# A six-phase transformer stack on one core: the expert layers' items placed by one table of slots, and one score bank and one maximum bank a slot

**Profile.** The page is one execution under the profiler, slowest core; times in us unless marked ns, Lnnn a source line. Parts: engine busy times, 40 slices in busy tenths (PEclk is TensorE's granted clock), DMA queues, the critical chain, the costliest instruction groups (busy, mean ns, idle before and its releaser), DMA issues.

```text
span 1683.4 us, 30060 instructions
## 1 busy us (share of the span) xinstructions
PE 1175.8 (70%) x10624; PEld 775.6 (46%) x10624; DVE 972.4 (58%) x3088; ACT 798.0 (47%) x1817; POOL 689.8 (41%) x679
## 2 busy tenths in 40 slices
PE   3688887887246788778887537664567888788753
PEld 3466665655112355555555424442233565455543
DVE  5345556555266767777734258844566677776331
ACT  3444445424115566667664212231455666666632
POOL 4223333336311244445434357651113355543452
PEclk9778889877558799999888858875687998999877
DMA  7000000000122243334322200003214244332233
GB/s 232 1 2 1 1 2 2 2 1 1 60 79 80 69 131 117 110 122 127 98 73 84 77 11 1 0 2 102 68 59 137 93 125 135 110 112 66 74 103 100
DMA packets 116332, 116.62 MB, mean 69 GB/s; under 512 B 9288, under 2 KB 100040, under 8 KB 116040
## 3 DMA queue, kind: packets, MB, share of 16 engines
q1 hardware_dynamic: 105184, 77.99, 15.0%
q0 software_dynamic: 11008, 36.81, 6.7%
HBM read 73.01 MB, written 42.15 MB: 68 GB/s over the span
## 4 chain that ended last, share of the span: by engine, by line
PE 39%; DVE 20%; issue 14%; POOL 11%; ACT 10%; DMA 4%; SPq 2%; ACTq 0%; POOLq 0%; DVEq 0%
DVE NM L1988 6%; PE bank L1435 5%; PE bank L1398 4%; PE bank L1464 4%; PE bank L1412 3%; PE bank L1451 3%; POOL scr_x L779 2%; PE bank L1173 2%; ACT HB L1013 2%; POOL YG L787 2%; PE bank L1231 2%; POOL rs L682 2%; PE bank L1202 1%; ACT ZN L1080 1%; DMA XD<-scr_x 1%
## 5 line engine op out<-in xcount | busy, mean ns | idle before, releaser
L1988 DVE TENSOR_REDUCE NM<-bank 128x2 f32<-128x512 f32 x512 | 345.8, 686 | 250.9 <-PE bank L1464 248.1
L1037 ACT ACTIVATE PBS<-bank 128x512 f32<-128x512 f32 x512 | 287.5, 599 | 293.7 <-PE bank L1451 293.4
L682 POOL TENSOR_TENSOR rs<-ve,half 128x4 f32<-128x4 f32 x88 | 90.4, 1027 | 472.9 <-DVE ve L1896 335.1
L1464 PE MATMUL bank<-KS,QS 48*128 48x256 bf16 x1024 | 115.6, 309 | 133.8 <-DVE NM L1988 106.7
L1435 PE MATMUL bank<-PBS,V 128*32 128x256 f32 x2048 | 161.6, 440 | 2.4 <-ACT PBS L1037 2.4
L1451 PE MATMUL bank<-QS,KS 50*128 50x256 bf16 x1024 | 109.0, 295 | 58.2 <-ACT PBS L1037 28.2
L1464 PEld LDWEIGHTS bank<-KS,QS 48*128 48x128 bf16 x1024 | 43.2, 101 | 185.3 <-DVE NM L1988 153.2
L779 POOL DMA_INDIRECT scr_x<-XS,POS x64 | 63.7, 996 | 103.1 <-DVE POS L1955 84.2
L1451 PEld LDWEIGHTS bank<-QS,KS 50*128 50x128 bf16 x1024 | 30.4, 96 | 151.8 <-issue 90.8
L910 ACT ACTIVATE DB<-bank 128x512 f32<-128x512 f32 x64 | 38.5, 602 | 128.3 <-PE bank L1187 128.1
L1398 PE MATMUL bank<-XT,W 128*128 128x128 f32 x512 | 79.6, 303 | 26.0 <-ACT HB L1013 25.7
(11 more groups left out here) (304 smaller groups left out, 2755.3 us busy)
## 6 DMA issues: line engine op xcount, KB each, us to landing
QS<-scr_q SPq DMA_DIRECT2D x64, 192.0 KB
KS<-scr_k SPq DMA_DIRECT2D x64, 192.0 KB
XD<-scr_x SPq DMA_DIRECT2D x16, 448.0 KB, 4.0
scr_q<-PQ SPq DMA_DIRECT2D x32, 192.0 KB, 2.2
scr_k<-PQ SPq DMA_DIRECT2D x32, 192.0 KB, 2.2
scr_q<-PQ SPq DMA_DIRECT2D x32, 128.0 KB, 2.1
scr_k<-PQ SPq DMA_DIRECT2D x32, 128.0 KB, 2.1
scr_y<-YB SPq DMA_DIRECT2D x16, 256.0 KB, 2.3
```

Of the source, the lines that this page charges most:

```text
L682: pool.tensor_tensor(rs_[:, :], ve_[:, :], half[:, 0:ve_.shape[1]], ALU.pow).then_inc(rstd_sem, 1)
L1037: act.activation(PB[i % PB_SLOTS][:, :, :], bank[1 + i % 2][:, :].rearrange("p (k t) -> p k t", k=2), ACT.Exp).then_inc(A.e, 1)
L1464: last = pe.matmul(bank[3 + a][:, u * T:(u + 1) * T], QS[par][r, b, g + u, qt * P:(qt + 1) * P], KS[par][r, b, g + u, :], start=True, stop ...
L1988: dve.tensor_reduce(NM[:, 2 * b + qt, h:h + 3:2], bank[3 + i % 2][:, :].rearrange("p (u t) -> p u t", u=2), AX_X, ALU.max, negate=True).th ...
```

**Timings so far.**

| what | value |
|---|---|
| median of 3 runs | 1692.45 us (1686.68 to 1696.88) |
| the profiled execution's own time | 1685.42 us, its span 1683.4 us |
| busy share: PE, DVE, ACT, POOL | 70%, 58%, 47%, 41% |
| expert layer 1, first step to last | about 460 to 960 us |
| attention | about 960 to 1140 us |
| expert layer 2 | about 1140 to 1684 us |

**Reference program.**

```python
x = x + 0.5 * L0_ffn(layernorm(x))
x = x + L0_attn(layernorm(x))            # gated linear attention
x = x + 0.5 * L0_ffn(layernorm(x))
x = x + 0.5 * L1_ffn(layernorm(x))       # expert layer
x = x + L1_attn(layernorm(x))            # one head, softmax over 256 keys
x = x + 0.5 * L1_ffn(layernorm(x))       # expert layer again

def L1_ffn(src):                         # 16 heads of 8 channels, 4 experts, 512 hidden
    q, k, v = (heads(src @ W + b) for W, b in ((Wq, bq), (Wk, bk), (Wv, bv)))
    probs = softmax(einsum('bqhd,bkhd->bhqk', q, k) * 8 ** -0.5)
    attn = einsum('bhqk,bkhd->bqhd', probs, v).reshape(B, T, 128) @ Wo + bo
    x = _layer_norm(src + attn, ln1_g, ln1_b)
    expert_idx = remainder(floor((x @ router_w + router_b)[..., 0]), 4)
    for e in range(4):
        y = relu(x @ W1[e] + b1[e]) @ W2[e] + b2[e]
        ff_out = ff_out + where(expert_idx == e, y, 0)
    return _layer_norm(x + ff_out, ln2_g, ln2_b)
```

**Change tried.** Every item of a step gets its slot from one table, which all engines read. Scores and maxima are made one slot at a time: slot i writes one score bank and one maximum bank, and waits for the read of the slot two before; the maxima take the other row group (64 x (1 - s % 2)). The second matmul group of an expert block (`down`) gets slots of its own. ScalarE writes the leading bf16 part with a second activation from the same bank, so VectorE's two copies go and GpSimd's first subtraction waits for ScalarE. The choice of expert has five slots and fewer small operations. The attention phase is unrolled and cut into pieces with slots; it starts at the same two places in the last steps of the expert layer, shares other banks, and its buffers lie elsewhere. The ffn and linear phases keep their code.

```diff
+AT = {"x_stats": 0, "x_moments": 0, "max1": 3, "div2": 6, "div3": 7, "z": 12, "z_stats": 13, "z_moments": 13, "q_mid":
+      11, "k_mid": 15, "acc": 14, "acc_stats": 17, "acc_moments": 17, "max0": 17, "take0": 24, "div0": 21, "div1": 24,
+      "x_add": 29, "take1": 30, "key": (21, 24, 25, 27, 28), "place": (30, 31, 31, 33), "m1T": 0, "turn2": 6, "turn3":
+      8, "x_turn": 7, "q": 9, "anT": 9, "k": 11, "wo": 12, "v": 13, "xd0": 14, "xd1": 14, "up": (15, 17, 19, 21, 23,
+      25, 27), "down": (18, 20, 21, 24, 27, 28, 30), "m0T": 17, "turn0": 19, "turn1": 24, "ranks": 30, "y": (4, 5),
+      "yt": 7, "qev": 9, "kev": 12, "anc": 9, "vev": 12, "zn": (17, 18), "en": (21, 22), "xt0": 13, "xt1": 14, "relu":
+      (15, 17, 19, 21, 23, 25, 27), "x_rstd": 0, "scatter": 2, "gather": 2, "v1": 4, "weights": 7, "rest1": (6, 14),
+      "z_rstd": 14, "rest2": (16, 17), "acc_rstd": 19, "xs": 20, "eg": 20, "yr": 28}
+
+
+TAIL = dict(AT)
+
+
+def placed(slot):
+
+    return sum(k for k, at in zip((2, 2, 2, 3), slot["place"]) if at < SLOTS_H)
...
-                        for kt in range(2):
-                            for a in range(2):
-                                r = slice(64 * a, 64 * a + KROWS)
-                                last = pe.matmul(bank[1 + a][:, kt * T:(kt + 1) * T],
-                                                 KS[1 - par][r, b, s // 2, kt * P:(kt + 1) * P],
-                                                 QS[1 - par][r, b, s // 2, :], start=True, stop=True)
-                        last.then_inc(A.s, 2)
                     if mx:
-                        qt, g = s // 8, s % 8 // 2 * 2
-                        if later(c * 32 + i):
-                            pe.wait_ge(A.red, c * 32 + i)
+                        if later(c * 32 + (i - 1)):
+                            pe.wait_ge(A.red, c * 32 + (i - 1))
                         if s == 0:
                             pe.wait_ge((A.qkl0, A.qkl1)[b], c * 64 + 64)
-                        for u in range(2):
-                            for a in range(2):
-                                r = slice(64 * a, 64 * a + SLOTS * D1)
-                                last = pe.matmul(bank[3 + a][:, u * T:(u + 1) * T],
-                                                 QS[par][r, b, g + u, qt * P:(qt + 1) * P],
-                                                 KS[par][r, b, g + u, :], start=True, stop=True)
-                        last.then_inc(A.mx, 2)
+                    for k in range(2):
+                        if att:
+                            r = slice(64 * (s % 2), 64 * (s % 2) + KROWS)
+                            last_s = pe.matmul(bank[1 + s % 2][:, k * T:(k + 1) * T],
+                                               KS[1 - par][r, b, s // 2, k * P:(k + 1) * P],
+                                               QS[1 - par][r, b, s // 2, :], start=True, stop=True)
+                        if mx:
+                            qt, g, a = s // 8, s % 8 // 2 * 2, 1 - s % 2
+                            r = slice(64 * a, 64 * a + SLOTS * D1)
+                            last_m = pe.matmul(bank[3 + s % 2][:, k * T:(k + 1) * T],
+                                               QS[par][r, b, g + k, qt * P:(qt + 1) * P],
+                                               KS[par][r, b, g + k, :], start=True, stop=True)
+                    if att:
+                        last_s.then_inc(A.s, 1)
+                    if mx:
+                        last_m.then_inc(A.mx, 1)
...
-                        if exp and first_slot(0) <= i <= first_slot(BLOCKS) and i % 2:
-                            block = (i - first_slot(0)) // 2
-                            if block < BLOCKS:
-                                up(n - 3, block)
-                            if block > 0:
-                                down(n - 3, block - 1)
-                        if mx and i == 19:
+                        if exp and i in slot["up"]:
+                            up(n - 3, slot["up"].index(i))
+                        if exp and i in slot["down"]:
+                            down(n - 3, slot["down"].index(i))
...
+                            act.activation(PQ[0][:, 0, :], ahead(n)[1][:, :], ACT.Identity, bias=wt("bq")[:, 0:1],
+                                           scale=float(D1) ** -0.5)
                             act.activation(qk32[0][:, :], ahead(n)[1][:, :], ACT.Identity, bias=wt("bq")[:, 0:1],
...
-                            pool.wait_ge(A.hi, c * 2 + (3 + h))
...
+                                pool.wait_ge((A.qev, A.kev)[h], c + 2)
...
-                    if i == 22:
+                    if i == 0:
                         dve.wait_ge(A.x1, c + 1)
                         dve.tensor_tensor(KP[:, :, :], XS[par][:, :, :], row4("rw"), ALU.mult).then_inc(E.keyed, 1)
-                    if i == 23:
+                    if i == 1:
                         dve.wait_ge(E.keyed, c + 1)
                         link(dve.tensor_reduce(key[0][:, :], KP[:, :, :], AX_X, ALU.add))
-                    if i == 24:
-                        link(dve.tensor_scalar(key[0][:, :], key[0][:, :], row("rb")[:, 0:1], None, ALU.add))
-                        link(dve.tensor_copy(kint[:, :], key[0][:, :]))
-                    if i == 25:
-                        link(dve.tensor_copy(key[1][:, :], kint[:, :]))
-                        link(dve.tensor_tensor(key[2][:, :], key[1][:, :], key[0][:, :], ALU.is_gt))
-                    if i == 26:
-                        link(dve.tensor_tensor(key[1][:, :], key[1][:, :], key[2][:, :], ALU.subtract))
-                        link(dve.tensor_copy(kint[:, :], key[1][:, :]))
-                    if i == 27:
+                    if i == 2:
+                        link(dve.tensor_scalar(kint[:, :], key[0][:, :], row("rb")[:, 0:1], None, ALU.add))
+                        link(dve.scalar_tensor_tensor(out=key[1][:, :], in0=key[0][:, :], scalar=row("rb")[:, 0:1],
+                                                      in1=kint[:, :], op0=ALU.add, op1=ALU.is_lt))
+                    if i == 3:
+                        link(dve.tensor_tensor(kint[:, :], kint[:, :], key[1][:, :], ALU.subtract))
                         link(dve.tensor_scalar(kint[:, :], kint[:, :], EXPERTS - 1, None, ALU.bitwise_and))
-                        link(dve.tensor_copy(key[2][:, :], kint[:, :]))
-                        dve.tensor_tensor(hot[:, 0:TP, :], over(key[2][:, :].unsqueeze(2), [P, TP, EXPERTS]),
+                    if i == 4:
+                        dve.tensor_tensor(hot[:, 0:TP, :], over(kint[:, :].unsqueeze(2), [P, TP, EXPERTS]),
...
-                            qt, a, g = s // 8, s % 2, s % 8 // 2 * 2
+                            qt, a, g = s // 8, 1 - s % 2, s % 8 // 2 * 2
                             dve.wait_ge(A.mx, c * 32 + (i + 1))
                             h = 2 * g + a
                             dve.tensor_reduce(NM[:, 2 * b + qt, h:h + 3:2],
                                               bank[3 + i % 2][:, :].rearrange("p (u t) -> p u t", u=2), AX_X,
...
-                        if pre and i == 10:
-                            dve.wait_ge(A.qev, c + 2)
-                            if later(c * 192 + 192):
-                                dve.wait_ge(A.scr, c * 192 + 192)
-                            dve.tensor_copy(PQ[0][:, 0, :], qk32[0][:, :]).then_inc(A.hi, 1)
...
+ATTN = {
+    92: ((0, "pre"), (0, "scale"), (0, "turn"), (0, "raw")),
+    104: ((1, "pre"), (1, "scale"), (0, "norm"), (0, "yx"), (1, "turn"), (1, "raw"), (0, "kq")),
+    128: ((2, "pre"), (2, "scale"), (1, "norm"), (1, "yx"), (0, "max"), (2, "turn"), (0, "exp"), (2, "raw"), (0,
+        "main"), (1, "kq")),
...
+    135: ((7, "max"), (7, "exp"), (7, "main")),
+}
+EXPERTS_AT = 135
...
-        LEADS = {"linear": {(PAIRS, i): i - 2 for i in range(PAIRS - 1)},
-                 "experts": {(PAIRS + 2, 28): -2, (PAIRS + 3, 8): -1}}
+        LEADS = {(PAIRS, i): i - 2 for i in range(PAIRS - 1)}
...
-        kqT = [z[:, :, :].rearrange("p t c -> p (t c)") for z in (ZN, ZG)]
+        kqT = [PBS[:, N * i:N * i + N] for i in (3, 4)]
```

More of the change, by code:

```diff
@@ L514, in experts_steps @@
             for n in range(start, PAIRS + 4):
-                step(n, n % 2, *stages(n), between if n > PAIRS + 1 else nothing)
+                step(n, n % 2, *stages(n), between if n >= PAIRS else nothing)
         def short_step(step, n):
@@ L537, in run_phases, with early_ffn, early_attn @@
                 follower = phases[after[0]](*after[1:]) if after else None
[L538 to L542, removed]
+                def early_ffn(n, i):
+                    if (n, i) in LEADS:
+                        short_step(follower, LEADS[n, i])
+                def early_attn(n, i):
+                    for q, piece in ATTN.get((n - PAIRS) * SLOTS_H + i, ()):
+                        follower(q, q % 2, piece)
                 def start_next():
@@ L548, in run_phases @@
                 if name == "linear":
```

(53 more changed lines are left out.)

431 lines of the change are left out of this document (248 added, 183 removed).

**Outcome.** New time over old: 0.9702, so faster.

The changed kernel takes 1640.84 us (median of 10 runs, 1631.23 to 1655.15) against 1692.29 us for the one before, run beside it: ratio 0.9702, 95% interval 0.9666 to 0.9738. The predicted time was 1598 us with a range of 1550 to 1645, so the time lies 4 us inside the range's upper end, and 51 us of the 94 us forecast came. The profiled execution has a span of 1634.8 us, 48.6 us less than before.

A forecast was written before the change was run, and what follows sets the result against it. The prediction took TensorE to set the pace in the expert layers once bank waits shrank, and VectorE to limit the attention. Its sum was 1692 - 70 - 20 - 4, about 1598 us, range 1550 to 1645.

The forecast's parts named there:

- the 94 us forecast: Whole kernel: 70 us from fourteen steps, 20 from the layers' first steps, 4 from draining steps, off 1692 us.
- its risks: Expert layers: new places make in-order engines wait for one another inside a step, 3 us a step, 42 us in all.
- the 20 us of the first steps: First step of each expert layer, where only maxima run: double banks take about 10 us off each.
- Step 1 of the prediction: Expert layers: VectorE and ScalarE wait for TensorE's scores, TensorE for freed banks; filling one bank during reads shrinks these waits.
- Step 2: Expert layers: TensorE sets the pace with 1.33 us of work a slot; at 90% busy, slot 1.47 us, step 47 us.
- The sum: Expert layers, n = 1 to 7, twice: steps go from 52 to 47 us, giving 14 x 5 = 70 us.
- Step 3: Expert layers: VectorE loses about 5 us a step (two copies, small choice operations), falling from 1.21 to some 1.05 us a slot.
- Step 4: First step of each layer: 29 maxima took 40 us, VectorE waited 17.6; double banks save about 10 us each.
- Step 5: Draining steps of the expert layers: shorter chains take off a few microseconds, 4 us in the sum.
- Step 6: Attention: order of operations and starting places stay, VectorE remains its limit; no change in time expected.
- The strongest opposite case: Waits at new places (42 us) and attention's shared bank (7 us on 8 items) use up the gain: about 1700 us; slower: 0.04.

**Why the prediction was right in sign and range, with half the forecast gain.**

**The main cause.** The kernel gained 51 us, most of it by the new places of the items in the step: with all items of the changed kernel (1641 us) at their old places it takes 1671 us. The steps of both expert layers are 60 us shorter, and the new places lose 11 us in the draining steps, after the last item's softmax; with the old places from step n = 8 on alone the kernel takes 1623 us. VectorE's lighter load and the single banks have a part too: putting VectorE's work back gives 1656 us, the pairs of banks back 1659. These effects overlap, so they do not add: the single banks alone, in the old kernel, took it from 1689 to 1674 us. Of the places, putting back the experts' alone gives 1642 us and all the others 1656.

A full step is one in which every stage has an item (n = 4 to 6 of the steps -1 to 11). All of them hold the same 428 recorded matmuls. TensorE was idle 9.4 to 10.9 us in each before, 7.9 to 10.3 us in the changed kernel with all old places, 6.2 to 6.3 us with all but the experts' places old, and 4.3 to 5.5 us with the change. The clock is not what differs: at a granted clock of 0.90 to 0.91 over the step it lasted 52.6 to 54.3 us with the old places and 50.9 to 51.0 with the new, at 0.97 it lasted 52.6 and 49.2 to 49.3.

**The range held in part by luck.** The time is 4 us inside it. The forecast put 70 us on the banks in the steps n = 1 to 7, and 53.6 came there, of which 37 are lost again with all items at their old places; the prediction had the places only among its risks. Meanwhile the 20 us of the first steps hardly came, and the draining steps went the other way.

**Step 1 of the prediction: a ping-pong of pairs of banks fills the full step, and single banks remove it. This failed.** The waits that it read were real: VectorE 64 us and ScalarE 69 us out of 250. But with the new banks alone in the old kernel the full steps stayed at 54.2 us (53.0 to 54.8 before), and with the pairs put back in the new kernel they stayed at 49.2 to 49.7 (49.2 to 51.0 with the change). Two waits of consumers were read as a cause, when TensorE had holes at given places of the step. In the old kernel these windows over one full step (694 to 748 us) show where (us, busy us and instructions of PE, PEld, DVE, ACT, POOL; granted clock, share of the DMA engines, GB/s):

```profile
694.00:700.00 6.00, 3.34 (x38) 1.40 (x38) 5.52 (x28) 3.14 (x7) 1.22 (x2) 0.98 0.43 146
700.00:706.00 6.00, 4.60 (x33) 2.06 (x34) 3.12 (x8) 2.61 (x8) 4.31 (x5) 0.50 0.20 64
706.00:712.00 6.00, 5.36 (x44) 2.78 (x44) 3.72 (x8) 4.32 (x10) 4.90 (x6) 0.96 0.45 129
712.00:718.00 6.00, 6.00 (x64) 4.51 (x62) 4.98 (x11) 4.76 (x10) 5.25 (x5) 1.00 0.64 204
718.00:724.00 6.00, 4.45 (x51) 2.96 (x50) 4.86 (x15) 3.57 (x12) 3.93 (x4) 1.00 0.23 92
724.00:730.00 6.00, 4.72 (x46) 4.02 (x48) 4.68 (x17) 5.67 (x17) 3.03 (x4) 1.00 0.72 214
730.00:736.00 6.00, 5.36 (x60) 4.10 (x60) 3.82 (x7) 4.92 (x14) 2.51 (x3) 1.00 0.36 109
736.00:742.00 6.00, 5.30 (x57) 3.94 (x56) 5.37 (x14) 3.88 (x12) 1.95 (x2) 1.00 0.22 80
742.00:748.00 6.00, 3.90 (x52) 2.32 (x51) 4.49 (x11) 3.04 (x6) 0.00 (x0) 1.00 0.20 56
```

and in the changed kernel (683 to 732 us):

```profile
683.00:689.00 6.00, 2.62 (x34) 1.06 (x34) 5.68 (x28) 2.84 (x6) 1.60 (x3) 1.00 0.38 119
689.00:695.00 6.00, 5.80 (x48) 2.59 (x44) 4.17 (x9) 4.60 (x10) 4.57 (x5) 0.72 0.30 96
695.00:701.00 6.00, 6.00 (x53) 3.13 (x52) 3.04 (x7) 5.35 (x11) 5.25 (x5) 1.00 0.42 122
701.00:707.00 6.00, 5.16 (x54) 3.47 (x51) 5.92 (x17) 4.42 (x12) 5.07 (x5) 1.00 0.61 178
707.00:713.00 6.00, 5.31 (x55) 3.48 (x52) 5.89 (x20) 5.21 (x15) 3.97 (x7) 1.00 0.58 204
713.00:719.00 6.00, 6.00 (x65) 4.48 (x63) 2.89 (x6) 4.38 (x13) 2.35 (x2) 1.00 0.61 180
719.00:725.00 6.00, 6.00 (x64) 4.25 (x60) 4.77 (x10) 5.18 (x15) 3.77 (x3) 1.00 0.40 129
725.00:732.00 7.00, 6.88 (x75) 5.06 (x73) 4.97 (x12) 4.66 (x11) 0.00 (x0) 1.00 0.15 48
```

Before, TensorE idles in eight windows out of nine, above all in the second half (6.3 us out of 30 from 718 on), where the experts, the choice and the divisions of several items meet. After, TensorE is full from 713 us on (0.1 us idle in 19), and the hole is at the step's beginning, where VectorE is busy 5.7 us out of 6 with the placing of tokens and statistics while TensorE is busy 2.6. The change did not remove this hole (2.7 us idle from 694 to 700 us before, 3.4 us from 683 to 689 us after). It is the places that filled the rest: in the second half of every full step TensorE is idle 4.3 us with the changed kernel's items at their old places, 1.1 to 1.6 us with either half of the places old, and 0.3 to 1.0 us with all new.

**Step 2: TensorE sets the pace, its work stays 1.33 us a slot, it reaches 90% busy, so a slot takes 1.47 us. The share was right and the work was not.** TensorE reached 90.5%, but a slot took 49.2 / 32 = 1.54 us, which is 1.39 us of busy time. Part of this is the single banks at the new places: in full steps of the same granted clock (0.93) the same matmuls keep TensorE busy 43.2 us with the pairs put back and 44.9 us with single banks, and the step is 49.2 to 49.7 us long in both. At the old places the two hardly differ (44.7 to 44.9 us with pairs and 44.9 to 45.2 with single banks, at 0.91). Why is not shown. So at the new places the single banks turned idle time of the full step into busy time and did not shorten it. In the two full steps that were granted 0.90 TensorE was busy 46.4 and 46.5 us, and they took 50.9 and 51.0 us.

The sum had two more faults. It took every step of n = 1 to 7 as 52 us long and 5 us shorter after. The fourteen steps took 50.0 us on average before (41.4 us in n = 1, 54.8 in the longest), so steps of 47 us would have given about 41 us; they took 46.1 us after, and 53.6 came. In the six full steps, the ones that the sum was made from, 3.9 us each came for the 5 forecast, and 30 us came from the lighter eight. And the shares of 1400 to 1520 us were not the same within a point: VectorE had 72.9% against 74.4 and ScalarE 64.8% against 67.1, which changes nothing in the sum.

The Trainium skill, page "TensorE: Matmul & The Clock Gate", section "Why this matters for your kernels", says that small matmuls in distinct row groups run at the same time, starting within 4 ns of each other. The trace agrees: a softmax score and a maximum score, now in different row groups, start 4 ns apart at 700.85 us and again at 700.97.

**Step 3: the relief of VectorE, 5 us a step, was left as margin, since TensorE would set the pace. This failed too, and its size was wrong.** With this work put back alone the kernel took 1656.4 us, 16 us more. But VectorE's busy time in a full step changed by 2.0 us, not 5: each of the two copies, priced like the 0.69 us maximum, took 0.54 us on average in the old kernel (0.42 to 0.75, six of them from 640 to 800 us), and the choice's small operations saved less than the rest of the 5. In the step n = 2 VectorE's busy time grew by 0.7 us and the step by 4.5, with the granted clock at 0.68 in place of 0.78. So it is not VectorE's load alone that counts. The copies also stand at the head of the next item's chain, since GpSimd subtracts only after them, and the changed kernel had taken VectorE out of it; load, chain and clock were not told apart, and the copies and the choice were put back together.

**Step 4: single banks take 10 us off the first step of each layer, 20 us in all. 2.7 us came.** The prediction read 29 maxima in 40 us, but the first 8 us of that window had none of them: the 32 of the step started within 33.8 us. They did get faster and start within 26.5 us now. But the step is not over then, and it was not before either: in layer 1 of the old kernel TensorE ended it with a wait of 5.3 us for the reload of the maxima. With the change TensorE waits 11.2 us for that reload in layer 2, and when the reload was issued ahead of the loads of the next item, TensorE waited 8.6 us for the next item's keys instead. So the first step is at least as long as the chain of the next item (statistics, projection, bf16 parts, store, reload), about 36 to 38 us, and the wait for TensorE that was read there sat beside it.

**Step 5: the draining steps get a little shorter, 4 us. They got 11 us longer,** and with the old slots from n = 8 on the whole 11 us and about 2 us more come back. After n = 8 the slots hold no maxima and no softmax, so what a slot fixes there is the order. In the new order second matmul groups of the last blocks stand behind a first group that waits for an eviction, and the last item's seven evictions take 18.0 us instead of 14.8 (0.9 of these 3.2 us under a granted clock of 1.2 GHz at the start). That is half of the 6.1 us between the two kernels' ends of layer 2; what the other 2.9 us, and the 6.8 us of the stretch with the attention, are made of was not traced, and in this run the places of all items were the old ones, not the experts' alone.

**Step 6: the attention keeps its time, although two matmul groups share a bank. This held:** with the old slots in the draining steps the stretch with the attention takes 256.6 us against 258.8 before.

The strongest opposite case, engines waiting for one another at the new places and 7 us an item for the shared bank, did not come; of its first half, only the draining steps lost by the new places.

**What to carry to other kernels.**

In a pipeline in which in-order engines walk the same slots, a wait for a bank says who came last, not what made the time: test a second bank by itself before it is priced, since here it gave nothing in the full steps (54.2 us with it alone in the old kernel), and the places of the items gave 3 us each. An average busy share does not say where a step loses time, and a step from the middle of a pipeline does not stand for the lighter ones at its ends; cut one step of each kind into windows, and look for the stretch where one engine is full and the others are not. A table of places that suits the full steps may not suit the steps that drain, where the slots fix only the order: here it lost 11 us there.

**What the runs showed of the hardware.**

The granted clock of TensorE falls to 1.2 GHz for 3.4 to 10.2 us in every full step, first between 1 and 8 us after its beginning, in both kernels: 0.50 from 700 to 706 us before, 0.72 from 689 to 695 after, each time behind a stretch of 6 us in which TensorE was busy 3.3 and 2.6 us. The longest single idle time of TensorE in the full steps was 2.05 us before and 1.67 after. In the first step's window, where it was busy 18.1 us out of 40, it was granted 0.54. Four of the changed kernel's six full steps were granted 0.93 to 0.97 and took 49.2 to 49.3 us, the other two 0.90 and took 50.9 and 51.0.

A store of 16 KB on SyncE's queue behind four loads of 192 KB landed 5.8 us after its issue at the median, and 1.6 us when it was issued ahead of them. The row is of the tile of the maxima in memory, first in the changed kernel, then with the maxima first:

```profile
DMA to landing us min/median/max: 2.2/5.8/6.8
```

```profile
DMA to landing us min/median/max: 1.4/1.6/3.4
```
